# Short GpSimd pauses between the indirect gathers of a graph network kernel

## What was changed

GpSimd runs a pause after some of its gathers. A pause is three memsets of a 128x1 tile, each followed by a wait until it has completed. In the build a pause follows the second and fourth gather of each step, 416 in all. In the weighted layers it does too (138, 206 and 138 in l3a, l3b and l3c). In l1 and l2 it follows the fourth gather only (69 in each). Nothing else in the program is touched.

```diff
+class Pause:
+    def __init__(self, pool, mark, paused, passed):
+        self.pool, self.mark, self.paused, self.passed, self.n = pool, mark, paused, passed, 0
+
+    def __call__(self):
+        for _ in range(3):
+            self.n += 1
+            self.pool.memset(self.mark[:], 0.0).then_inc(self.paused, 1)
+            wait_apart(self.pool, self.paused, self.n, self.passed)
...
+        mark = sb("mark", [P, 1])
...
+                    pause = Pause(nc.gpsimd, mark, paused, passed)
                     for j in range(HS):
                         if j >= RING:
                             wait_apart(pool, pre_done, j - RING + 1, passed)
...
                             ).then_inc(gathered[j % RING], 16)
+                            if t % 2 == 1:
+                                pause()
...
                                 ).then_inc(gathered[j % RL], 16)
-
-
+                                if t % pause_at == pause_at - 1:
+                                    pause()
+
+
+                        pause, pause_at = Pause(nc.gpsimd, mark, paused, passed), 2 if exact else 4
```

More of the change, by code:

```diff
@@ L522, in build @@
             edge_mul, pre_done, msg_done, passed = sem("edge_mul"), sem("pre_done"), sem("msg_done"), sem("passed")
-            hot_ready, step_sum, added = sem("hot_ready"), sem("step_sum"), sem("added")
+            hot_ready, step_sum, added, paused = sem("hot_ready"), sem("step_sum"), sem("added"), sem("paused")
             staged_out = [sem(f"staged_out{q}") for q in range(STAGES)]
@@ L1340, in layer @@
                                                            sem(f"rest_keep_{name}"), sem(f"rest_free_{name}"))
-                passed = sem(f"passed_{name}")
+                passed, paused = sem(f"passed_{name}"), sem(f"paused_{name}")
                 high_ready, high_off = sem(f"high_ready_{name}"), sem(f"high_off_{name}")
```

## What the kernel has to compute

```python
x = ln(x + gru(x, segsum(relu(concat(x[src], edge_attr) @ W1.T + b1) @ W2.T + b2, dst)))
x = ln(x + relu(segsum(x[src] * dis[src] * dis[dst], dst) @ W.T + b))     # both edge directions
x = ln(x + prelu(segsum((x @ W)[src] * dinv[src] * dinv[dst], dst) + b))
# three convolutions, edge weights in norm, widths 128 -> 256 -> 256 -> 128
h = relu(segsum((x @ W1)[src] * norm, dst) + b1)
h = relu(segsum((h @ W2)[src] * norm, dst) + b2)
x = ln(x + segsum((h @ W3)[src] * norm, dst) + b3)
```

## Where the time went without the edit

| | before |
|---|---|
| median of three runs | 4510.72 us |
| profiled execution, its own time | 4509.45 us |
| its span | 4507.7 us |
| PE busy | 3798.7 us (84%) |
| DVE busy | 3025.7 us (67%) |
| POOL busy | 2809.9 us (62%), 2366 instructions |
| ACT busy | 1490.8 us (33%) |
| gathers of the build (L899) | 832, mean 1449 ns |
| gathers of the layers (L1426) | 1516, mean 995 to 1091 ns by layer |

### Profiler output for the unedited kernel

How to read it: one execution, slowest core, us unless ns; L and a number is a source line. 1 busy time by engine, 2 the same in 40 slices (tenths; PEclk the granted TensorE clock), 3 DMA queues, 4 the chain that set the end, 5 groups by cost and what they waited for, 6 DMA issues and landing times. The chain is left out here.

```text
span 4507.7 us, 82745 instructions
## 1 busy us (share of the span) xinstructions
PE 3798.7 (84%) x30748; PEld 2542.5 (56%) x30767; DVE 3025.7 (67%) x6100; ACT 1490.8 (33%) x3044; POOL 2809.9 (62%) x2366
## 2 busy tenths in 40 slices
PE   4788999999999843388887987899989899997999
PEld 3667888888888833244444444455455555554444
DVE  8899999999999868555553344455446566623665
ACT  2334666666656522000000000233134434412332
POOL 4767888888888600166662776677356756615773
PEclk7877999999999866699998999899999999998999
DMA  4444777777777732499995776899755655537997
GB/s 141 131 127 138 234 241 246 246 246 240 234 230 238 226 139 70 143 346 322 307 328 156 249 237 190 281 325 328 259 200 190 212 168 191 190 133 246 331 326 262
DMA packets 612760, 1019.73 MB, mean 226 GB/s; under 512 B 90373, under 2 KB 417441, under 8 KB 611977
## 3 DMA queue, kind: packets, MB, share of 16 engines
q1 hardware_dynamic: 476556, 774.14, 50.5%
q0 software_dynamic: 90848, 199.74, 15.2%
q10 hardware_dynamic: 44956, 40.55, 2.8%
HBM read 737.40 MB, written 276.75 MB: 225 GB/s over the span
## 5 line engine op out<-in xcount | busy, mean ns | idle before, releaser
L899 POOL DMA_INDIRECT x<-p_table,src_i x832 | 1205.4, 1449 | 345.0 <-issue 232.9
L1426 POOL DMA_INDIRECT rows_b<-x_table,low_src x552 | 577.3, 1046 | 582.3 <-POOLq L141 303.6
L1426 POOL DMA_INDIRECT rows_a<-h_table,low_src x412 | 449.5, 1091 | 239.0 <-issue 121.1
L878 ACT CAST st_cnt<-ps_mat 128x512 bf16<-128x512 f32 (+1 forms) x825 | 441.0, 590 | 439.7 <-PE ps_deg L793 371.7
L1505 PE MATMUL po_l3b<-mat_l3b,rows_b 128*128 128x512 f32 (+1 forms) x1372 | 568.5, 561 | 19.7 <-DMA mat_l3b<-weights_fwd 18.8
L1505 PE MATMUL po_l3a<-mat_l3a,rows_a 128*128 128x512 f32 (+1 forms) x882 | 375.1, 572 | 28.7 <-DMA mat_l3a<-weights_fwd 27.9
L1505 PE MATMUL po_l3c<-mat_l3c,rows_a 128*128 128x512 f32 (+1 forms) x882 | 374.8, 572 | 16.1 <-DMA mat_l3c<-weights_fwd 15.4
L1505 PEld LDWEIGHTS po_l3b<-mat_l3b,rows_b 128*128 128x128 f32 x1372 | 240.8, 195 | 240.4 <-issue 220.0
L654 DVE TENSOR_TENSOR rows_a<-rows_a,slots 128x1792 bf16<-128x1792 bf16 (+1 forms) x198 | 366.6, 1884 | 1.4
L808 PE MATMUL ps_mat<-rows_a,hot_s 128*128 128x128 bf16 x4851 | 359.4, 226 | 8.6
L1505 PE MATMUL po_l<-mat_l,rows_a 128*128 128x512 bf16 (+1 forms) x1323 | 294.7, 378 | 81.6 <-DVE mat_l L1745 80.8
(11 more groups left out here) (404 smaller groups left out, 7345.4 us busy)
## 6 DMA issues: line engine op xcount, KB each, us to landing
weights_fwd<-st_wt SPq DMA_DIRECT2D x396, 256.0 KB
mat_l<-counts_fwd SPq DMA_DIRECT2D x112, 896.0 KB
mat_l3a<-weights_fwd SPq DMA_DIRECT2D x56, 1792.0 KB
mat_l3c<-weights_fwd SPq DMA_DIRECT2D x56, 1792.0 KB
counts_rev<-st_cnt SPq DMA_DIRECT2D x588, 128.0 KB
rev_l<-counts_rev SPq DMA_DIRECT2D x84, 896.0 KB, 10.1
mat_l3b<-weights_fwd SPq DMA_DIRECT2D x42, 1792.0 KB
counts_fwd<-st_cnt SPq DMA_DIRECT2D x396, 128.0 KB
```

The source lines that it names most:

```text
L878: nc.scalar.copy(st_cnt[:, q, :, j * 2 * P:j * 2 * P + n_col], ps_mat[:, f % 3, :].rearrange("p (d c) -> p d c", d=2)[:, :, 0:n_col]).then ...
L899: pool.indirect_dma_start(ring[:, j % RING, t * FD:(t + 1) * FD], None, p_table, bass.IndirectOffsetOnAxis(src_i[:, j * TH + t:j * TH + t ...
L1426: pool.indirect_dma_start(ring[:, j % RL, t, :], None, table, bass.IndirectOffsetOnAxis(low_src[:, j * TH + t:j * TH + t + 1].bitcast(U32), 0)
```

## A guess before measuring

The prediction took GpSimd's gather queue to set the pace in much of the program, with pauses going straight into it: 4511 + 190 (build) + 75 (l3a) + 70 (l3c) + 30 (l3b) + 25 (l1, l2) - 40 = 4861 us, range 4590 to 5130 us.

## On the chip

The edit cost 19.1% of the run time.

The changed kernel takes 5371.36 us (median of 8 runs, 5362.14 to 5378.73), where the kernel before takes 4510.75 us beside it. The ratio is 1.1906, with a 95% interval of 1.1893 to 1.1919: 861 us slower. The profiled execution took 5353.59 us with a span of 5351.8 us. The forecast was the right way and 511 us short, outside its range.

A forecast was written before the change was run, and what follows sets the result against it.

The forecast's parts named there:

- GpSimd was seen to be full: Matrix build, 900 to 1200 us: busy time plus 165 issue gaps fill 299.5 of 300 us, so no slack hides a pause.
- The cost of a pause was taken as 0.6 us: Every pause: three memsets at 0.15 to 0.25 us each with their waits; 416 pauses in the build make 250 us.
- all of the 59 us: Build: 59 us of waits for ring room, taken off 250 us of pauses as slack, leaving +190 us.
- the term: l3a and l3c: 138 pauses, 83 us in each, nearly all exposed beside 7 and 10 us of waits: +75 and +70.
- 118 us of waits for room: l3b: these waits take most of the 124 us that 206 pauses cost, leaving +30 us.
- 25 us were forecast: l1 and l2 together: 138 pauses, 83 us, beside 120 us of waits for room, uneven between them: +25 us.
- A gain elsewhere of 40 us: Whole kernel: likeliest gain for anything else from less port or queue pressure, subtracted from the sum as 40 us.
- The opposite case: Build gathers' 0.5 us excess is waiting that pauses absorb, so pauses are free: near 4470 us; faster by over 0.2%: 0.10.

## Afterwards

### Why the prediction had the direction right and the size wrong

**The main cause.** GpSimd's queue of gathers was full or nearly so in the build, in l2, l3a and l3c, and it had only 118 us of waits for room in l3b. Each pause holds that queue up. With three waited memsets behind every second gather, a pause adds 1.2 us: from the end of one gather to the start of the next it takes 1.5 us instead of 0.30 us. The build has 416 pauses and lost 337 us (1496.6 to 1833.6 us from first to last gather). The layers with 620 pauses lost 509 us, and the whole went from 4510.75 to 5371.36 us. That it is the full queue, and not a disturbance of other engines, was shown for the build by leaving out half of its gathers: the kernel then took 4478.8 us without the build's pauses and 4481.8 us with all 416 of them. For the layers no such pair was run. There it rests on the sums below, and on a run with the pauses of the build alone, in which l3a and l3c kept their times (429.1 and 416.2 us).

**GpSimd was seen to be full: right.** The forecast read 299.5 of 300 us as filled between 900 and 1200 us: 250 us busy and 165 issue gaps of 0.30 us. VectorE's waits for gathered rows then grew from 7.1 to 271.2 us in the build.

**The cost of a pause was taken as 0.6 us: this is the step that failed.** The forecast took 0.1 us busy and up to 0.15 us of wait for each memset. That part was right: three memsets and their two gaps take 0.65 us in the build (139.5 us busy, and 832 gaps of about 0.157 us, over 416 pauses). It left out what the last wait does to the following gather, which starts 0.83 us after the memset and not the 0.30 us that lie between two gathers. So a pause adds 0.65 + 0.53 = 1.18 us, twice the forecast. Two runs show that this belongs to the wait. With one waited memset per pause the kernel still took 4939.9 us, beside 4514.6 us for the kernel before, and the 0.88 us gap stayed. With three memsets per pause, but a wait only for those of the pause before, it took 4524.9 us, and the gather followed 0.15 us behind the last memset. It belongs to the gather as well: a memset behind the same kind of wait starts after 0.15 us.

The Trainium skill, in Perfetto Trace Analysis, section DMA Instruction — SWDGE (GPSIMD), lets the sequencer fetch and decode the next instruction once one is pushed into the wait queue, before its descriptors are generated. The two runs agree with that: the gap is short where the wait is already met and long where the queue has to run empty first. Which part of the sequencer's work fills the 0.53 us the traces do not show.

**The sum, with the measured cost.** In the build it is 416 x 1.18 = 491 us. Off it come the waits for ring room, which fell from 59.3 us in 74 waits to 0.9 us in one. Only 37 us of that is slack, since 73 of those gathers would have had a gap of 0.30 us in any case. Off it come also 121 us because gathers became shorter (1205.4 to 1084.5 us busy). That leaves 333 us against 337 measured; slightly longer plain issue gaps (0.34 against 0.31 us, 13 us in all) would take it to 346 us. The forecast took off all of the 59 us and nothing for shorter gathers, and it was too low by 241 us on the pauses.

**The layers.** Forecast and measured were +75 and +148 us in l3a, +70 and +155 us in l3c, +30 and +126 us in l3b. In l3a and l3c the term was right but for the price of a pause: 138 x 1.15 = 159 us, less 13 and 3 us of shorter gathers, is 146 and 156 us. In l3b the forecast let 118 us of waits for room take most of the 124 us of pauses. At the true price there are 237 us of pauses, the waits for room fell by 93 us and the gathers became 15 us shorter, which leaves 129 us. For l1 and l2 together 25 us were forecast and 80 us came. l1 lost nothing (-4 us), since GpSimd waited for ring room there. l2 lost 84 us, about 69 x 1.2 us: of the 120 us of waits that the group of both layers shows, 103.2 us were in l1 and 17.4 us in l2.

**A gain elsewhere of 40 us was subtracted: wrong.** Outside the gathers themselves nothing got faster. In the two kernels with half of the build's gathers, the DMA engines' share (0.66 and 0.65), VectorE's busy time (1140.5 and 1141.8 us in 1200 us) and TensorE's clock (0.93) are the same without and with pauses.

**The opposite case, that pauses only move waiting out of the gathers, did not come true.** The excess of a build gather over 0.94 us did shrink, by 0.15 us on average or 121 us in all, but that is a quarter of what the pauses cost. Nor do pauses alone bring it. With half of the build's gathers, where VectorE stayed 95% busy with and without pauses, the mean gather took 1.635 us without and 1.603 us with all 416 of them. In the changed kernel VectorE's load fell from 94% to 76% (300 to 1500 us), and that may be why the gathers became shorter. No run changed VectorE's load alone.

**TensorE's clock is, by the traces, a result and not a cause.** The mean granted clock fell from 0.913 to 0.854, and TensorE's busy time rose from 3798.7 to 4074.5 us. The changed kernel in l3a, in order of time:

```profile
3401.07 1.96 PE L1525 MATMUL po_l3a<-mat_l3a,rows_a 128*128 128x512 f32 x4
3408.76 0.80 PE L1496 MATMUL pa_l3a<-hot_l3a,split_l3a 128*128 128x64 bf16 x12 [5.72 <-issue]
3409.37 7.20 PE L1525 MATMUL po_l3a<-mat_l3a,rows_a 128*128 128x512 f32 x12
...
3430.98 0.80 PE L1496 MATMUL pa_l3a<-hot_l3a,split_l3a 128*128 128x64 bf16 x12 [4.94 <-issue]
3431.59 3.76 PE L1525 MATMUL po_l3a<-mat_l3a,rows_a 128*128 128x512 f32 x4
```

TensorE stood for 5.72 and 4.94 us before the step that needs gathered rows. The granted clock was 1.00 (2.4 GHz) from 3395 to 3401 us, and 0.50 (1.2 GHz) behind the two idle stretches, from 3408.7 to 3412 and from 3431.2 to 3434.5 us. Four matmuls took 1.96 us at the higher level (0.49 us each) and 3.76 us at the lower one (0.94 us each). But l3a grew by 148 us, and its pauses less the shorter gathers account for 146 us in GpSimd's queue. TensorE idled for 118 of 576 us there, where it had idled for 12 of 428 us before. So hardly anything is left over for the clock: its loss lies in time in which TensorE would have waited anyway. This was worked out from the traces, and no run changed the clock alone. With the build's pauses alone the overall clock also fell, to 0.876, and l3a and l3c kept their times.

### What to carry to other kernels

Price a wait on GpSimd by what it does to the instruction behind it: a wait for the newest instruction costs its own gap and also the head start of a gather that follows. If an ordering wait is needed between gathers, make it one that was met long ago. Here that was a wait for the memsets of the pause before, and its cost was within the noise. Before anything is put into an engine's queue, add its issue gaps to its busy time: GpSimd at 83% busy in the build was at 100% with them. Read slack by stage, too, since a group that joins two layers can show 120 us that only one of them has.

### What the runs showed of the hardware

- A gather of 128 rows that follows another starts 0.30 us after its end. Behind a memset that is waited for, it starts 0.78 to 0.88 us after it. Behind three memsets that are not waited for it starts 0.15 us after the last.
- Smallest memsets with a wait between them are 0.15 us apart; three without waits take 0.17 us together.
- A gather in the build took 0.94 us of GpSimd at the least and up to 6.4 us. Its mean was 1.449 us where VectorE was busy 94% of the time and 1.303 us where it was busy 76%. VectorE's multiplications (128x1792 and 128x1536) keep 1.88 us at the median without and with pauses (1882 and 1888 ns). The Trainium skill, in SBUF — State Buffer, section SBUF: two separate sides, says that GpSimd cannot write descriptors while VectorE runs an operation in a 2-port mode. The longer gathers here agree in direction, but no run here tells which of VectorE's operations held them up. The memsets took 98 ns at the median and 574 ns at most.
